# One core, one tower of pair products: the last chunk's last eight pairs done for half of the samples at a time

### Which function is being tuned?

```python
idx_i, idx_j = _pair_indices(F)
xi = x[:, idx_i, :]
xj = x[:, idx_j, :]
t = jnp.einsum('bpe,pef->bpf', xi, W)
p = jnp.einsum('bpf,bpf->bp', t, xj)
h = p @ dense_w + dense_b
mu = jnp.mean(h, axis=-1, keepdims=True)
var = jnp.mean(jnp.square(h - mu), axis=-1, keepdims=True)
out = (h - mu) * jax.lax.rsqrt(var + LN_EPS) * gamma + beta
...
h = jnp.concatenate([z, dense_ctx], axis=1)
h = jnp.maximum(h @ W_top1 + b_top1, 0.0)
h = jnp.maximum(h @ W_top2 + b_top2, 0.0)
y = h @ W_top3
```

### Which lines change?

The last chunk takes pairs 48 and 49 before pairs 40 to 47. Those eight then go as four units of two pairs, first for samples 0 to 255 of the chunk (a), then as four units again for samples 256 to 511 (b). A unit fills the same buffers as a pair did: two pairs side by side, 256 columns each, and VectorE multiplies them in one operation of the same size. The sums of part b go to `side_ps` and are joined with what `h_ps` holds in the center product. Part a's norm is put among part b's units, its first layer ahead of the last unit's sums, and its second layer's products around part b's norm and first layer. The `spin` matmuls are gone.

```diff
+LAST = CHUNKS - 1
+HB, HQ = CB // 2, CB // 2 // 4
+HALVED = 42
+UNITS = ((40, 41), (42, 43), (44, 45), (46, 47))
+SECOND = HALVED + len(UNITS)
+assert SECOND + len(UNITS) == NP
+assert PAIRS[48] == ("full", 9, 8) and PAIRS[49][0] == "diag"
...
+def whole(c, p):
+    return c < LAST or p < HALVED
+def pair_at(c, p):
+    return p + 8 if c == LAST and p in (40, 41) else p
+def unit_at(p):
+    return (UNITS[p - HALVED], 0) if p < SECOND else (UNITS[p - SECOND], 1)
...
+        a_ps, a_more_ps = h_ps[:, :], t_ps[:, 1, 0, :]
+        b_ps = t_ps[:, 1, 1, :]
+        b_hid2_ps = [side_ps[:, 0:HB], t_ps[:, 1, 0, 0:HB]]
...
+            def tail_norm(half, ps, cent, var, sq, centred, root):
+                act.wait_ge(cent, 1)
+                nc.scalar.activation(ln_sq[:, quarter(half)], ps[:, 0:HQ], ACT.Square).then_inc(sq, 1)
+                act.wait_ge(ln_op, LAST * LN_OPS)
+                nc.scalar.activation(ln_cent[:, quarter(half)], ps[:, 0:HQ], ACT.Copy).then_inc(centred, 1)
+                act.wait_ge(var, 1)
+                nc.scalar.activation(ln_root[:, quarter(half)], ps[:, HQ:2 * HQ], ACT.Sqrt, bias=eps[:, 0:1]).then_inc(root, 1)
...
-            sums_out(CHUNKS - 1)
-            mlp_step(CHUNKS - 1, 0, last_ps(0))
-            mlp_step(CHUNKS - 1, 1, last_ps(1))
+            sums_out(LAST)
+            tail_norm(0, a_ps, a_cent, a_var, a_sq, a_centred, a_root)
+            act.wait_ge(a_norm, 1)
+            for j in range(BT):
+                rows = slice(32 * j, 32 * j + DENSE)
+                nc.scalar.activation(z_cols[0:DENSE, j * HQ:(j + 1) * HQ], ln_z[rows, quarter(0)], ACT.Identity,
+                                     bias=beta_sb[rows, 0:1], scale=gamma_sb[rows, 0:1]).then_inc(a_z, 1)
+            act.wait_ge(summed, pair_no(LAST, NP - 1))
+            nc.scalar.activation(h_more[:, :], side_ps[:, 0:HB], ACT.Copy).then_inc(more_out, 1)
+            tail_norm(1, b_ps, b_cent, b_var, b_sq, b_centred, b_root)
+            act.wait_ge(b_norm, 1)
             for j in (0, 1):
-                norm_out(CHUNKS - 1, j)
-            act.wait_ge(last_mm, 1)
+                rows = slice(32 * j, 32 * j + DENSE)
+                nc.scalar.activation(z_last[rows, :], ln_z[rows, quarter(1)], ACT.Identity,
+                                     bias=beta_sb[rows, 0:1], scale=gamma_sb[rows, 0:1]).then_inc(b_z, 1)
+            act.wait_ge(b_hid, 1)
             for m in range(M1):
-                nc.scalar.activation(last_hid1[:, 0:2, m, :], last_hid[:, 0:2, m, :], ACT.Relu, bias=b1_sb[:, m:m + 1])\
-                  .then_inc(last_act, 1)
-            act.wait_ge(last_mm, 2)
-            nc.scalar.activation(hid2[:, 0, :], last_ps(0), ACT.Relu, bias=b2_sb[:, 0:1]).then_inc(last_act, 1)
-            act.wait_ge(last_mm, 4)
-            act.wait_ge(y_out, 16 * (CHUNKS - 1))
-            nc.scalar.activation(y_sb[:, :], last_ps(2)[:, 0:128], ACT.Copy).then_inc(last_act, 1)
-            act.wait_ge(last_act, M1 + 2)
-            act.dma_start(out[CHUNKS - 1], y_sb[0:128:32, :]).then_inc(y_out, 16)
-            act.wait_ge(y_out, 16 * CHUNKS)
+                nc.scalar.activation(hid1[:, m, HB:HB + 2 * HQ].rearrange("p (j n) -> p j n", j=2),
+                                     t_ps[:, 0, :, m * HQ:(m + 1) * HQ], ACT.Relu, bias=b1_sb[:, m:m + 1]).then_inc(b_relu_act, 1)
+            act.wait_ge(a_hid2, 1)
+            for m in range(M2):
+                nc.scalar.activation(hid2[:, m, samples(0)], a_ps[:, samples(m)], ACT.Relu, bias=b2_sb[:, m:m + 1])\
+                  .then_inc(a_relu2, 1)
...
+            act.wait_ge(y_out, 16 * LAST)
+            for half, (ps, y_ok) in enumerate(((a_ps, a_y), (b_ps, b_y))):
+                act.wait_ge(y_ok, 1)
+                nc.scalar.activation(y_sb[:, quarter(half)], ps[:, 0:HQ], ACT.Copy).then_inc(y_copied, 1)
+                act.wait_ge(y_copied, half + 1)
+                act.dma_start(out[LAST, 2 * half:2 * half + 2, :].rearrange("a (b n) -> (a b) n", b=2),
+                              y_sb[0:128:32, quarter(half)]).then_inc(y_out, 16)
+            act.wait_ge(y_out, 16 * (CHUNKS + 1))
...
+                if not whole(c, p):
+                    (p0, p1), at = unit_at(p)
+                    g = x_of(c, PAIRS[p0][2])
+                    assert x_of(c, PAIRS[p1][2]) == g + 1
+                    x = x_cols[:, g:g + 2, samples(at)].rearrange("p (o k) s -> p o k s", o=1)
+                    nc.vector.tensor_tensor(u[:, n % U_RING].rearrange("p i (k s) -> p i k s", k=2),
+                                            t_ps[:, n % T_RING].rearrange("p i (k s) -> p i k s", k=2),
+                                            x.to_broadcast([128, 2, 2, HB]), ALU.mult).then_inc(u_ok, 1)
+                    return
...
+            def tail_norm(half, root, centred, rstd, norm):
+                dve.wait_ge(root, 1)
+                nc.vector.reciprocal(ln_rstd[:, quarter(half)], ln_root[:, quarter(half)]).then_inc(rstd, 1)
+                dve.wait_ge(rstd, 1)
+                dve.wait_ge(centred, 1)
+                dve.wait_ge(z_ok, BT * LAST)
+                nc.vector.tensor_tensor(ln_z[:, quarter(half)], ln_cent[:, quarter(half)], ln_rstd[:, quarter(half)], ALU.mult)\
+                  .then_inc(norm, 1)
...
-            for n in range(LN_OPS):
-                norm_op(CHUNKS - 1, n)
+                    if c == LAST and p == NP - 2:
+                        tail_norm(0, a_root, a_centred, a_rstd, a_norm)
             dve.wait_ge(small_in, 16 * len(small))
-            dve.wait_ge(ln_op, CHUNKS * LN_OPS)
+            dve.wait_ge(mlp_mm, mlp_no(LAST - 1, MLP_STEPS - 1))
+            for m in range(M1):
+                dve.wait_ge(a_hid, m // 2 + 1)
+                nc.vector.tensor_scalar(hid1[:, m, samples(0)], (a_ps if m < 2 else a_more_ps)[:, samples(m % 2)],
+                                        b1_sb[:, m:m + 1], 0.0, ALU.add, ALU.max).then_inc(a_relu, 1)
...
+            tail_norm(1, b_root, b_centred, b_rstd, b_norm)
+            dve.wait_ge(b_norm, 1)
             for j in (2, 3):
...
+            dve.wait_ge(b_hid2, 2)
+            nc.vector.tensor_scalar(hid2[:, 1, samples(1)], b_hid2_ps[1], b2_sb[:, 1:2], 0.0, ALU.add, ALU.max)\
+              .then_inc(b_relu2_dve, 1)
...
+            def unit_half(p, half):
+                n = half_no(LAST, p, half) - 1
+                pairs, part = unit_at(p)
+                for k, pair in enumerate(pairs):
+                    a, at = PAIRS[pair][1], W_START[pair]
+                    for i in range(2):
+                        rows = slice((2 * half + i) * EMB, (2 * half + i + 1) * EMB)
+                        last = nc.tensor.matmul(t_ps[:, n % T_RING, i, samples(k)], w_sb[rows, at:at + ROW],
+                                                x_cols[rows, x_of(LAST, a), samples(part)], start=True, stop=True)
+                return last
...
+                if not whole(c, p):
+                    unit_half(p, half).then_inc(t_ok, 1)
+                    return
+                p = pair_at(c, p)
+                kind, a, b = PAIRS[p]
...
+            def halved_sums(p, half, n):
+                pairs, part = unit_at(p)
+                for i in range(2):
+                    r = 2 * half + i
+                    ps = (side_ps[32 * r:32 * r + DENSE, 0:HB] if part else h_ps[32 * r:32 * r + DENSE, samples(0)])
+                    for k in range(2):
+                        last = nc.tensor.matmul(ps, dw[:, 4 * pairs[k] + r, :], u[:, n % U_RING, i, samples(k)],
+                                                start=p == SECOND and k == 0, stop=p in (SECOND - 1, NP - 1) and k == 1)
+                return last
...
+            def tail_cent(half, ps):
+                for j in range(BT):
+                    out_ps = ps[32 * j:32 * (j + 1), 0:HQ]
+                    last = nc.tensor.matmul(out_ps, center_sb[:, :], h_sums[:, half * HB + j * HQ:half * HB + (j + 1) * HQ],
+                                            start=True, stop=half == 0)
+                    if half:
+                        last = nc.tensor.matmul(out_ps, center_sb[:, :], h_more[:, j * HQ:(j + 1) * HQ], start=False, stop=True)
+                return last
...
+                        last = halved_sums(p, half, n)
+                        continue
+                    pair = pair_at(c, p)
                     for i in range(2):
...
+                    if c == LAST and p == SECOND + 1:
+                        pe.wait_ge(h_out, CHUNKS)
+                        tail_cent(0, a_ps).then_inc(a_cent, 1)
+                    if c == LAST and p == SECOND + 2:
+                        pe.wait_ge(a_sq, 1)
+                        pe.wait_ge(a_centred, 1)
+                        tail_var(0, a_ps).then_inc(a_var, 1)
+                    if c == LAST and p == SECOND + 1:
+                        pe.wait_ge(mlp_act, mlp_no(LAST - 1, MLP_STEPS - 1))
...
-            def spin(times):
-                for _ in range(times):
```

(147 more changed lines are left out.)

### What does the profiler show before the change?

One profiled execution on the slowest core, in us unless ns is written; L12 is line 12 of the kernel. 1 busy time (PEld: TensorE's weight loads), 2 busy tenths in 40 slices (PEclk: granted clock), 3 DMA queues, 4 the chain that ended last, 5 costly groups with the idle time before them and its releaser, 6 DMA issues.

```text
span 594.6 us, 12450 instructions
## 1 busy us (share of the span) xinstructions
PE 569.3 (96%) x5333; PEld 163.6 (28%) x5335; DVE 531.9 (89%) x516; ACT 300.7 (51%) x222; POOL 402.3 (68%) x421
## 2 busy tenths in 40 slices
PE   2799998999999999999999999999999999999996
PEld 1232222222223222223223222222222222222223
DVE  6999998989999988799999988799999998799972
ACT  3564899899916920199925931089941101000012
POOL 6777777777777777777777777777777777750000
PEclk9999999999999999999999999999999999999999
DMA  8495211201010021001120010000000000000000
GB/s 237 147 294 137 50 16 49 49 15 49 14 53 14 14 50 14 14 15 49 14 50 17 14 51 14 14 16 13 14 15 16 14 14 14 15 12 0 1 1 1
DMA packets 19751, 23.80 MB, mean 40 GB/s; under 512 B 8801, under 2 KB 16433, under 8 KB 19441
## 3 DMA queue, kind: packets, MB, share of 16 engines
q1 hardware_dynamic: 6224, 16.00, 8.5%
q0 software_dynamic: 13344, 6.90, 7.9%
q10 hardware_dynamic: 128, 0.11, 0.1%
HBM read 23.03 MB, written 0.07 MB: 39 GB/s over the span
## 4 chain that ended last, share of the span: by engine, by line
PE 78%; DVE 8%; ACT 7%; issue 5%; DMA 1%; SPq 0%; DVEq 0%; ACTq 0%
PE t_ps L655 29%; PE h_ps L672 25%; PE side_ps L640 11%; DVE u L512 5%; PE side_ps L706 4%; PE t_ps L662 4%; ACT hot L377 3%; ACT hot L380 3%; PE side_ps L703 2%; DVE hot L551 1%; PE t_ps L781 1%; PE t_ps L640 1%; DMA iota_sb<-in_iota 1%; DVE parts L541 0%; DVE x_rows L536 0%
## 5 line engine op out<-in xcount | busy, mean ns | idle before, releaser
L512 DVE TENSOR_TENSOR u<-t_ps,x_cols 128x1024 f32<-128x1024 f32 x400 | 465.1, 1215 | 40.8 <-PE t_ps L655 36.8
L289 POOL DMA_INDIRECT x_rows<-in_table,index x416 | 401.4, 965 | 127.9 <-issue 126.5
L655 PE MATMUL t_ps<-x_cols,w_sb 32*128 32x512 f32 x1440 | 227.4, 640 | 2.6 <-ACT x_cols L358 1.3
L672 PE MATMUL h_ps<-u,dw 128*16 128x512 f32 x1600 | 212.8, 595 | 0.2
L377 ACT ACTIVATE hot<-wide,iota_sb 128x2048 bf16<-128x2048 f16 x66 | 131.4, 1991 | 16.1 <-PE side_ps L640 14.2
L380 ACT ACTIVATE hot<-hot 128x2048 bf16<-128x2048 bf16 x66 | 126.1, 1911 | 2.1
L655 PEld LDWEIGHTS t_ps<-x_cols,w_sb 32*128 32x128 f32 x1440 | 71.2, 182 | 162.7 <-DVE u L512 84.4
L640 PE MATMUL side_ps<-hot,parts 128*32 128x512 bf16 x1296 | 88.5, 387 | 14.9 <-DVE hot L551 11.7
L672 PEld LDWEIGHTS h_ps<-u,dw 128*16 128x16 f32 x1600 | 38.1, 95 | 97.7 <-issue 60.9
L640 PEld LDWEIGHTS side_ps<-hot,parts 128*32 128x32 bf16 x1296 | 26.6, 96 | 101.1 <-issue 57.1
L420 ACT ACTIVATE hid<-side_ps,b_sb 128x512 f32<-128x512 f32 x6 | 4.1, 689 | 70.5 <-PE side_ps L706 70.5
(11 more groups left out here) (53 smaller groups left out, 80.7 us busy)
## 6 DMA issues: line engine op xcount, KB each, us to landing
wide<-wide_scratch SPq DMA_DIRECT2D x14, 512.0 KB
x_rows<-in_table,index POOLq DMA_INDIRECT x416, 2.4
x_rows<-in_pick_tables SPq DMA_DIRECT2D x3, 512.0 KB, 6.1
dw<-in_dense_w SPq DMA_DIRECT2D x4, 336.0 KB, 11.0
w_sb<-in_w_pairs SPq DMA_DIRECT2D x1, 1216.0 KB
w_sb<-in_w_pairs SPq DMA_DIRECT2D x1, 960.0 KB, 15.5
w_sb<-in_w_pairs SPq DMA_DIRECT2D x1, 704.0 KB, 9.5
x_rows<-in_pick_tables SPq DMA_DIRECT2D x1, 640.0 KB, 4.2
```

The costliest lines, as they stand in the source:

```text
L289: pool.indirect_dma_start(x_rows[:, ring_of(c, s), n, :], None, table, bass.IndirectOffsetOnAxis(ap=index[:, j, c, n:n + 1], axis=0),).the ...
L512: nc.vector.tensor_tensor(u[:, n % U_RING], t_ps[:, n % T_RING], x_cols[:, g:g + 1, :].to_broadcast([128, 2, CB]), ALU.mult).then_inc(u_ok, 1)
L655: last = nc.tensor.matmul(t_ps[:, n % T_RING, i, :], w_sb[rows, at:at + ROW], x_cols[rows, x_of(c, a), :], start=True, stop=True)
L672: last = nc.tensor.matmul(h_ps[32 * r:32 * r + DENSE, :], dw[:, 4 * p + r, :], u[:, n % U_RING, i, :], start=p == 0, stop=p == NP - 1)
```

### What were the times without the change?

| what | value |
|---|---|
| median of 3 runs (lowest, highest) | 597.76 us (597.29, 599.56) |
| the profiled execution: its time, its span | 596.42 us, 594.6 us |
| busy: TensorE matmuls, VectorE, ScalarE, GpSimd | 569.3, 531.9, 300.7, 402.3 us |
| last multiply of the last chunk: start, length | 574.25 us, 1.23 us |
| last copy of y ends, its DMA is issued | 592.59 us, 592.61 us |
| granted TensorE clock, whole span | 1.0 |

### Faster or slower?

The edit hardly moved the run time (+0.27%).

The changed kernel takes 599.74 us, the median of 22 runs (596.15 to 601.67), against 597.98 us for the kernel before (22 runs, 596.59 to 599.56). The ratio is 1.0027, 95% interval 1.0015 to 1.0038: slower by about 1.6 us, where 0.6 us faster was forecast. The profiled execution took 599.75 us with a span of 598.0 us and a mean granted clock of 0.988.

A forecast was written before the change was run, and what follows sets the result against it. VectorE's gapless multiplies bound the last pairs, then a 19.1 us tail. Tail 2.5 us shorter, less 0.7 and 0.7 added before it, gains 1.1; less 0.5 for halved matmuls: 597.76 - 0.6 = 597.2 us, range 595.0 to 602.5.

The forecast's parts named there:

- the strongest way to slower: Last chunk's eight units: halves in one tile do not overlap, about 1.1 us more each, 606.0 us; slower by over 0.5%: 0.24.
- the strain on the loop of pairs: Last pairs: VectorE multiplies without a gap, 15.47 of 15.50 us busy, so stretching this loop could move the time.
- Matmuls of 256 columns overlap nearly as well as those of 512: Halved units on TensorE: smaller matmuls were taken to overlap across tiles nearly as well, charged 0.5 us over eight units.
- Part a's norm on a full VectorE: Before the tail: the first half's reciprocal and multiply on saturated VectorE add 0.7 us.
- 0.7 us for VectorE waiting behind TensorE's added center and variance products: Before the tail: the first half's center and variance products on TensorE, counted as a 0.7 us stall.
- 0.5 us for the doubled number of matmuls: Halved pairs: as many columns in twice as many matmuls, charged 0.5 us over eight units.
- the tail as 2.5 us shorter: After the last multiply: 5.0 us removed, less 0.7, 0.6 and about 1.2 us put back, makes it 2.5 us shorter.
- the last sums: In the tail: the first half's first layer stands ahead of them, so they end about 1.2 us later.

The follow-up runs named there:

- the changed kernel's second profile: The changed kernel measured once more with nothing edited, on another chip of the same kind: 599.67 us (9 runs), ratio to before 1.0024.

### Why was the prediction wrong?

**The main cause.** The change took out the matmuls that had kept TensorE busy in the tail (what runs behind the last multiply), and put a 1.52 us wait for the norm of part a (samples 0 to 255) in front of a first layer that uses 32 of the array's 128 rows. Within a microsecond of that layer's start the granted clock fell from 2.4 to 1.2 GHz and stayed there for 10 us, and the tail took 20.9 us instead of 19.1. With seven spin matmuls put into that wait, the clock stayed at 2.4 GHz, the tail took 17.2 us and the kernel 596.45 us, 0.17% under the kernel before (ratio 0.9983), where the changed kernel is 0.27% over it. The fall costs some 3.7 us in the traces: part a's first layer 3.24 against 1.92 us, the last sums 1.93 against 1.08, part a's first two second-layer products 2.01 against 1.06, the center and variance products 1.05 against 0.74 together, and 0.4 in the stretch of the norm of part b (samples 256 to 511), where six second-layer records took 2.57 us and outgrew the norm that should have hidden them.

**The step that failed.** The forecast priced every matmul of the new tail by durations read at the full clock. The removal of the spins stood in the diff, and I gave it no term and no rival; the strongest way to slower that I named was another. The kernel before without its spins, and nothing else changed, took 601.08 us (ratio 1.0052), 3.1 us more: they were worth more than the whole forecast gain of 0.6 us.

The Trainium skill, page "TensorE: Matmul & The Clock Gate", section "Part 1: The HAM clock gate", says that a gate passes half or all of the clock according to how busy TensorE has lately been. By that rule, the traces agree: they show the two levels 0.50 and 1.00, the lower one behind idle time, the upper one again after some 10 us of nearly unbroken matmuls (8.47 us busy in the 9 us from 578 to 587 us of the changed kernel's second profile).

**The 1.52 us of idle time alone was not it either.** The runs of the changed kernel and its variants make a small table:

| ahead of part a's first layer | rows it uses | clock behind it | median, ratio to before |
|---|---|---|---|
| idle 1.52 us (the changed kernel) | 32 | 0.50 for 10 us | 599.74 us, 1.0027 |
| the wait filled with spins | 32 | 1.00 | 596.45 us, 0.9983 |
| no wait, other data | 32 | 1.00 | 595.59 us, 0.9959 |
| idle 1.52 us, other data | 128 | 1.00 | 597.10 us, 0.9986 |

Filling or removing the wait is enough to keep the clock up. So was the first layer on 128 rows, but it also read other values, and no run had the wait, those values and 32 rows together; whether the rows or the values counted was not tested. One reading, also not tested, is that the wait and the matmuls on a quarter of the rows add up. A longer wait was enough without them: in the kernel before without its spins the clock fell 0.8 us before its 32-row first layer began, after 2.0 us without a matmul. The changed kernel itself does not always fall: two of its 31 runs had mean clocks of 0.994 and 0.996, too high for 10 us at half the clock, and took 596.15 and 594.66 us.

**What held.** Only the tail and the strain on the loop of pairs could move the time; I had said so. Matmuls of 256 columns overlap nearly as well as those of 512: a unit's sums took 1.12 us against the pair's 1.11, its products 1.30 against 1.32, and the rival that priced each unit 1.1 us higher (606 us) did not happen. Part a's norm on a full VectorE costs about 0.7 us: 0.54 + 0.22 = 0.76 us.

**What was off in size.** I charged 0.7 us for VectorE waiting behind TensorE's added center and variance products, and 0.5 us for the doubled number of matmuls. From the start of the 42nd pair of the last chunk to the end of its last multiply, the changed kernel took 22.61 us and the kernel before 21.78. Of the 0.83 us, 0.76 is the norm, so the two charges together were worth 0.1 us and not 1.2. I took the tail as 2.5 us shorter; at the held clock it was 1.9 us (17.2 against 19.1). Most of that difference is in the last sums: they end 2.74 us behind the last multiply with part a's first layer ahead of them, against 1.10 us before, so 1.6 us later and not 1.2. These errors nearly cancel, which is luck: a net 0.6 us gain was forecast, and with the clock held the kernel gained 1.0 us (0.17% of 597.6), interval 0.4 to 1.6. It is luck too that the range, 595.0 to 602.5 us, holds the measured 599.74 us, since none of the forecast's terms led there.

### What carries over to other kernels?

In a tail of short, dependent steps, the clock of TensorE is a term of the sum: when a change removes filler matmuls or adds a wait there, price its matmuls at both levels of the clock, and look at the granted clock in fine stretches before asking what the new work costs. A wait for a norm should be cheaper when work of the same engine can stand in it, which no run here tried with real work; the last unit's sums were issued behind that wait though they did not need it, and the multiply that half of them read had ended by about 576 us, inside the wait. When the clock explains a loss, undo it on both sides: filling the one wait in the changed kernel and emptying the waits in the kernel before gave the same story from two ends.

### What did the runs show of the hardware that was not expected?

A 1.52 us wait was followed by the lower clock when matmuls on 32 rows of the array came next, and by the full clock when matmuls of as many columns on 128 rows, with other values, did. In the kernel before without its spins, 2.0 us without a matmul were followed by the lower clock before any 32-row matmul ran. Sixteen float32 records of 256 columns, two after two on the same tile, overlapped with the other tiles as well as eight of 512 (1.12 against 1.11 us). And the same kernel differed between runs by more than the change moved it: at a mean clock of 0.983 it took 601.2 to 601.7 us, at 0.994 596.15 us.
